# Mamba loop: GpSimd makes three of the four quarters' products with silu(z) and with dt times u, in place of VectorE

## The chip, the cores and the metric

The kernel runs on one core of a Trainium2 chip. The time is device time of one execution in microseconds. The core has TensorE (PE in the rows), VectorE (DVE), ScalarE (ACT), GpSimd (POOL) and SyncE (SP), each with its own instruction queue, which runs in order; semaphores tie the queues together.

## The reference

A two-layer decoder over x of 4 x 256 tokens of width 256, all f32: layer 0 is a Mamba block, a cross attention and a feed-forward block with a Hadamard-rotated W2; layer 1 a fast-weight (TTT) block, a cross attention with rotary positions and a mixture of 16 experts with 2 shared ones. After each block comes a residual sum and a layer norm. The change lies in the Mamba block (and in a wait of the expert block's end). For each of 512 channels and 16 states, with xz = x W_in, u = silu(conv(xz_u) + b), z the other half, dt = softplus(u W_x,dt W_dt + b_dt), B and C also from u W_x:

```
h[t] = exp(dt[t] * A[state]) * h[t-1] + (dt[t] * u[t]) * B[t, state]     (h = 0 ahead of each sequence)
y[t] = sum over states of h[t] * C[t, state] + D * u[t]
out  = (y * silu(z)) W_out,   then  x = layernorm(x + out)
```

The expert block's last step adds two routed rows, each times its weight, to every token, and a layer norm follows.

## The kernel before

Channels lie on the 128 partitions, in four blocks (m = 0 to 3), and all 1024 tokens along the free dimension. The Mamba loop works on quarters: `quarter(buffer, k)` is two channel blocks by 512 tokens (two sequences), 128x1024 f32 elements in two stretches of 512. It has 64 steps (`STEPS`), 16 states for each of four quarters; `it` is the step, `k = it // 16` the quarter, `st = it % 16` the state. Below, "step 4 of quarter 1" means st = 4, k = 1, and softplus work at step 4 of quarter k prepares quarter k + 1.

In a step, ScalarE makes the decay exp(dt * A) by two exponentials (`decay`, L1078). The input term dt*u*B comes in one of two ways. For two steps of three (`on_act`, it % 3 != 0) ScalarE multiplies turned DTU by a column of B (`term`, four instructions, L1089), and TensorE transposes the result into PSUM (`turn_term`, eight transposes, L566). For the third step TensorE spreads a row of B over the partitions in bank 6 (`spread_b`, L546) and VectorE multiplies it with DTU (`input_term`, L1483). VectorE scans along time (L1510) into H, which has two buffers. GpSimd multiplies H with C (L1978) into HC, three buffers; SyncE fetches C's rows (L430, four buffers). TensorE sums HC over the 16 states with an identity matmul into banks 4 and 5 (`sum_y`, L538), three steps behind. A scan waits for the GpSimd product of two steps before, since it overwrites that H; GpSimd waits for the sum of three steps before. Decays and terms alternate between two buffers in SBUF and four banks in PSUM.

Three pieces of work come once a quarter, between the steps, and stand in each engine's queue where the loop's `if st == ...` puts them:

- st = 2: `gate_y` of the quarter before, on VectorE: two instructions read banks 4 and 5 and add D * u (L1492), which frees the banks for the next sums (`y_used`), and one multiplies by silu(z) in place (L1496). At the same st, ScalarE's `softplus` makes Abs, Exp and Ln of the coming quarter (L1047 to L1051), with a table load before and after the Ln.
- st = 4: `softplus_out` of the coming quarter, on VectorE: four instructions that end in dt (L1458, L1460, L1462, L1466), then dt times u into DTU (L1468), then a memset (L1471) that puts a huge dt on the first token of each sequence, so that its decay is 0; it signals `dt_ready`.
- st = 8 and 9: `turn_dtu`, TensorE turns DTU over in two halves of four transposes through bank 7 (L556), and ScalarE copies each half to SBUF (`turned`, L1060). The second half waits for the copy of the first.

The order in each queue is written out by hand. After step 63, `gate_y(3)` runs, and TensorE waits for the four `y_ready` and multiplies with W_out.

At the kernel's end SyncE loads the routed rows, one DMA for each of eight token tiles (L465). VectorE adds them to X (L1872, two for each tile), takes the tile's statistics (L1876, L1878), aggregates four tiles at a time (L1881), takes the inverse root, normalises and hands the tiles to the stores (L468); it does so in two groups, tiles 0 to 3 and 4 to 7.

Of the kernel before, what the change touches and what calls it, by code (L numbers as in the profile page):

```python
# [14 lines left out]
ALU = mybir.AluOpType  # L15
# [6 lines left out]
NT = T // P  # L22
# [118 lines left out]
def quarter(buffer, k):  # L141
# [5 lines left out]
    bc_copied bc_out turned_ps turned_copied tb_ready dbt_ps hc_ready y_used hc_summed bc_ready dbu_ready b_ps  y_ready out_ps p_ready sc_ps p_normed  # L147
# [11 lines left out]
def decoder(nc: bass.Bass, dram, out: bass.AP):  # L159
    with ExitStack() as ctx:  # L160
        def sem(name):
            return ctx.enter_context(nc.semaphore(name))
# [239 lines left out]
        yy_in = [sem(f"yy_in{n}") for n in range(NT)]  # L402
# [6 lines left out]
        def _(sp):  # L409
# [54 lines left out]
            for i in range(NT):  # L464
                sp.dma_start(YY6[:, :, i, :], yy[:, :, i, :]).then_inc(yy_in[i], 16)  # L465
# [7 lines left out]
        def _(pe):  # L473
# [11 lines left out]
            def mamba():  # L485
# [93 lines left out]
                for it in range(STEPS):  # L579
                    k, st = it // NS, it % NS  # L580
                    if it + 1 < STEPS and not on_act(it + 1):
                        spread_b(it + 1)
                    if on_act(it):
                        turn_term(it)
                    if st in (8, 9) and k + 1 < 4:
                        turn_dtu(k + 1, st - 8)
                    if it >= 3:
                        sum_y(it - 3)
# [413 lines left out]
        def _(act):  # L1002
# [7 lines left out]
            def mamba():  # L1010
# [95 lines left out]
                for it in range(STEPS):  # L1106
# [7 lines left out]
                    if st in (8, 9) and k + 1 < 4:  # L1114
                        turned(k + 1, st - 8)
# [218 lines left out]
        def _(dve):  # L1334
            steps = [0]

            def step(instruction):
                steps[0] += 1
                instruction.then_inc(S["dve_step"], 1)
# [94 lines left out]
            def mamba():  # L1434
# [19 lines left out]
                def softplus_out(k):  # L1454
# [11 lines left out]
                    step(dve.tensor_tensor(dt, spz, dt, ALU.add))  # L1466
                    settle()
                    step(dve.tensor_tensor(dtu, dt, quarter(U, k), ALU.mult))  # L1468
                    settle()

                    dve.memset(dt.rearrange("p m (b t) -> p m b t", b=2)[:, :, :, 0:1], STEP0_DT).then_inc(S["dt_ready"], 1)  # L1471
# [14 lines left out]
                def gate_y(k):  # L1486
# [8 lines left out]
                    dve.wait_ge(S["y_used"], k + 1)  # L1495
                    dve.tensor_tensor(y, y, quarter(ZS, k), ALU.mult).then_inc(S["y_ready"], 1)  # L1496

                input_term(0)
                for it in range(STEPS):
# [15 lines left out]
                    if st == 4 and k + 1 < 4:  # L1515
                        softplus_out(k + 1)
                gate_y(3)
# [229 lines left out]
            def experts():  # L1747
# [119 lines left out]
                for lo, hi in ((0, 4), (4, NT)):  # L1867
                    for i in range(lo, hi):
                        dve.wait_ge(yy_in[i], 16)
# [43 lines left out]
        def _(pool):  # L1913
# [58 lines left out]
            def mamba():  # L1972
                for it in range(STEPS):
                    pool.wait_ge(S["h_ready"], it + 1)
                    pool.wait_ge(c_in[it % 4], 16 * (it // 4 + 1))
                    if it >= 3:
# [4 lines left out]
                        .then_inc(S["hc_ready"], 1)  # L1981

# [179 lines left out]
```

## Time and profile before

| what | before |
|---|---|
| device time, median of 3 runs | 1273.41 us |
| lowest and highest of the runs | 1265.42, 1277.29 us |
| the profiled execution's own time | 1274.35 us |
| its span | 1272.4 us |
| TensorE busy | 1047.5 us (82%) |
| VectorE busy | 793.4 us (62%) |
| ScalarE busy | 614.8 us (48%) |
| GpSimd busy | 468.0 us (37%) |
| Mamba loop, first to last scan | 67.67 to 291.5 us |

The span runs from the first to the last instruction of the profiled execution; its time is measured from outside and has 2 us around the span. An engine is busy while one of its instructions runs, so the shares don't add up to 100%, and a busy engine need not be the one that others wait for. In the timeline rows "x2" means that two instructions of the same kind, back to back, share a row and the duration is of both together. TensorE's matmul times are modelled, and it can overlap neighbours.

### The profile page before, as it was taken

How to read it: one execution, taken by the hardware profiler on the slowest of the kernel's cores; microseconds unless marked ns; L12 is line 12 of the kernel's file. 1: busy time of each engine (PE TensorE's matmuls, PEld its weight loads, DVE VectorE, ACT ScalarE, POOL GpSimd, SP SyncE). 2: the span in 40 equal slices, each digit the busy share in tenths (PEclk: the TensorE clock that was granted, in tenths of full speed). 3: DMA queues.
4: the chain of work that ended last, by engine and by line, in shares of the span. 5: the costliest groups of instructions: out<-in, count | busy, mean ns of one | idle time of the engine just before them, and what ended most of it. 6: DMA issues, size and time to landing. Idle time of an engine off the chain costs nothing.

```text
span 1272.4 us, 13786 instructions
## 1 busy us (share of the span) xinstructions
PE 1047.5 (82%) x4166; PEld 643.7 (51%) x4166; DVE 793.4 (62%) x1825; ACT 614.8 (48%) x1580; POOL 468.0 (37%) x705
## 2 busy tenths in 40 slices
PE   7858696897778999767998999899998999986770
PEld 3334343455444448443565656565666566755650
DVE  5369999985787124795665757674767566351326
ACT  3486687860544320324665466636664566211220
POOL 0037575771053300124123441425242431145771
PEclk9978898999888999877998999999999999988996
DMA  6112231320980000000000000000000000007563
GB/s 237 38 41 74 59 93 63 93 75 1 359 245 1 0 1 3 28 1 1 1 1 1 1 1 1 1 1 1 1 1 1 1 1 1 1 30 245 186 184 101
DMA packets 34584, 69.04 MB, mean 54 GB/s; under 512 B 3688, under 2 KB 21100, under 8 KB 33744
## 3 DMA queue, kind: packets, MB, share of 16 engines
q1 hardware_dynamic: 29776, 51.77, 12.6%
q0 software_dynamic: 4736, 16.40, 4.0%
q8 instruction: 34, 0.56, 0.2%
q14 instruction: 38, 0.31, 0.1%
HBM read 58.69 MB, written 17.72 MB: 60 GB/s over the span
## 4 chain that ended last, share of the span: by engine, by line
PE 37%; DVE 20%; ACT 10%; POOL 7%; issue 7%; DMA 1%; SPq 0%; DVEq 0%; POOLq 0%; ACTq 0%
PE psum L673 4%; PE psum L783 4%; PE psum L882 4%; PE psum L859 4%; PE psum L963 3%; PE psum L817 3%; DVE arena L1709 3%; PE psum L807 2%; ACT arena L1269 2%; POOL arena L1978 2%; ACT arena L1126 2%; PE psum L681 2%; PE psum L872 2%; DVE arena L1720 2%; DVE arena L1549 2%
## 5 line engine op out<-in xcount | busy, mean ns | idle before, releaser
L1978 POOL TENSOR_TENSOR arena<-arena 128x1024 f32<-128x1024 f32 x64 | 151.2, 2372 | 141.6 <-DVE arena L1510 136.4
L2020 POOL TENSOR_TENSOR arena<-arena 128x512 f32<-128x512 f32 x48 | 52.7, 1099 | 265.6 <-DVE arena L1688 265.3
L1709 DVE TENSOR_REDUCE arena<-psum 128x1 f32<-128x512 f32 x128 | 87.9, 686 | 99.0 <-PE psum L859 55.8
L538 PE MATMUL psum<-arena 128*128 128x512 f32 x256 | 126.0, 627 | 12.6 <-POOL arena L1978 6.7
L882 PE MATMUL psum<-arena 128*128 128x256 f32 x512 | 124.0, 384 | 5.6 <-ACT arena L1284 5.6
L859 PE MATMUL psum<-arena 128*128 128x512 f32 x256 | 125.3, 615 | 2.7 <-ACT arena L1243 2.7
L882 PEld LDWEIGHTS psum<-arena 128*128 128x128 f32 x512 | 97.8, 192 | 46.4 <-issue 27.1
L1510 DVE TENSOR_TENSOR_SCAN arena<-arena,psum 128x1024 f32<-128x1024 f32 x42 | 95.5, 2277 | 22.0 <-PE psum L566 10.6
L1284 ACT ACTIVATE arena<-psum 128x512 f32<-128x512 f32 x128 | 73.5, 596 | 60.8 <-PE psum L872 60.0
L1269 ACT ACTIVATE arena<-psum,arena 128x512 f32<-128x512 f32 x128 | 98.6, 782 | 5.6 <-DVE arena L1711 5.6
L872 PE MATMUL psum<-arena 128*128 128x128 f32 x512 | 77.1, 282 | 26.5 <-DVE arena L1720 23.5
L783 PE MATMUL psum<-arena 128*128 128x512 f32 x192 | 93.9, 616 | 1.8 <-DVE arena L1741 1.8
L872 PEld LDWEIGHTS psum<-arena 128*128 128x128 f32 x512 | 58.3, 143 | 54.4 <-DVE arena L1720 38.9
L566 PE MATMUL psum<-arena 128*128 128x128 f32 x336 | 51.0, 301 | 36.8 <-ACT arena L1089 22.9
L538 PEld LDWEIGHTS psum<-arena 128*128 128x128 f32 x256 | 47.9, 203 | 58.1 <-issue 43.5
L1213 ACT ACTIVATE arena<-psum 128x512 f32<-128x512 f32 x48 | 28.5, 594 | 98.8 <-PE psum L783 98.8
L566 PEld LDWEIGHTS psum<-arena 128*128 128x128 f32 x336 | 42.7, 156 | 64.7 <-ACT arena L1089 41.7
L1089 ACT ACTIVATE arena<-arena 128x256 f32<-128x256 f32 x168 | 71.1, 495 | 0.0
L1682 DVE TENSOR_TENSOR arena<-arena 128x512 f32<-128x512 f32 x48 | 33.8, 703 | 59.1 <-ACT arena L1213 59.1
L1720 DVE TENSOR_SCALAR arena<-arena 128x512 f32<-128x512 f32 x128 | 63.6, 497 | 4.6
L1126 ACT ACTIVATE arena<-psum,arena 128x256 f32<-128x256 f32 x64 | 29.9, 478 | 75.1 <-DVE arena L1535 75.1
L859 PEld LDWEIGHTS psum<-arena 128*128 128x128 f32 x256 | 45.7, 198 | 38.5 <-issue 34.8
(271 smaller groups left out, 2121.1 us busy)
## 6 DMA issues: line engine op xcount, KB each, us to landing
arena<-bc_rows SPq DMA_DIRECT2D x64, 256.0 KB, 3.1
experts_of<-in_moe SPq DMA_DIRECT2D x3, 2048.0 KB, 23.9
arena<-in_attn SPq DMA_DIRECT2D x1, 5408.0 KB, 23.6
rows_of<-arena SPq DMA_DIRECT2D x1, 3983.5 KB, 41.6
arena<-in_ffn SPq DMA_DIRECT2D x1, 3136.0 KB, 10.5
arena<-in_in SPq DMA_DIRECT2D x4, 512.0 KB, 6.0
arena<-in_ctx SPq DMA_DIRECT2D x1, 2048.0 KB, 15.2
arena<-rows_to SPq DMA_DIRECT2D x8, 256.0 KB, 4.8
```

Of the source, the lines that this page charges most:

```text
L538: mm = pe.matmul(bank(4 + j), ident, HC[:, it % 3, j * HALF:(j + 1) * HALF], start=(st == 0), stop=(st == NS - 1))
L566: mm = pe.transpose(psum[:, 2 * (it % 2) + j, t * P:(t + 1) * P], TB[i % 2][:, t, j * P:(j + 1) * P], ident)
L783: mm = pe.matmul(bank(7 if n >= EARLY else 6 + n % 2), src[:, k, i * P:(i + 1) * P], w[:, k, lo:lo + 512], start=(k == 0), stop=(k == KD - 1))
L859: mm = pe.matmul(bank(2 * (h % 2) + m), QTR[:, h, m * P:(m + 1) * P], KTR[:, h // 4, :], start=True, stop=True)
L872: mm = pe.transpose(psum[:, 4 + m, kt * P:(kt + 1) * P], PR5[:, h % 2, m, kt * P:(kt + 1) * P], ident)
L882: mm = pe.matmul(psum[:, 6, 0:L], V5[:, kt, (h // 4) * HD:(h // 4 + 1) * HD], PT5[:, kt, :], start=(kt == 0), stop=(kt == KT - 1))
L1269: act.activation(PR5[:, h % 2, m, :], bank(2 * (h % 2) + m), ACT.Exp, scale=q_rs[:, c:c + 1], bias=nbias[:, g % 4:g % 4 + 1], accum_out=ps ...
L1284: act.activation(PT5[:, :, m * P:(m + 1) * P], bank(4 + m).rearrange("p (k n) -> p k n", k=KT), ACT.Copy).then_inc(S["pt5_copied"], 1)
L1510: dve.tensor_tensor_scan(H[:, it % 2, :], decay, term, 0.0, ALU.mult, ALU.add).then_inc(S["h_ready"], 1)
L1709: step(dve.tensor_reduce(nmax[:, g % 4:g % 4 + 1], bank(2 * (h % 2) + m), AX.X, ALU.max, negate=True))
L1720: dve.tensor_scalar(PR5[:, h % 2, m, :], PR5[:, h % 2, m, :], rinv[:, g % 4:g % 4 + 1], None, ALU.mult)\
L1978: pool.tensor_tensor(HC[:, it % 3, :].rearrange("p (m t) -> p m t", m=2), H[:, it % 2, :].rearrange("p (m t) -> p m t", m=2), CB[:, it % 4 ...
```

## The change

- `softplus_out` ends, for quarters 1 to 3, with dt (a new semaphore `dt_summed`). GpSimd multiplies dt by u at its st = 5, behind that step's H times C, and signals `dtu_made`; VectorE's memset moves to st = 8, into the new `first_steps`. For quarter 0 everything stays on VectorE, ahead of the loop.
- `gate_y` of quarters 0 to 2 ends with `y_used`. GpSimd multiplies y by silu(z) at its st = 2 of the next quarter, behind that step's H times C. Quarter 3 stays on VectorE.
- `turn_dtu` and `turned` move from st = 8 and 9 to st = 10 and 11.
- The last loads signal two semaphores in place of eight: VectorE waits for all four loads of a group before its first tile.

```diff
-        yy_in = [sem(f"yy_in{n}") for n in range(NT)]
+        yy_in = [sem(f"yy_in{n}") for n in range(2)]
...
-                sp.dma_start(YY6[:, :, i, :], yy[:, :, i, :]).then_inc(yy_in[i], 16)
+                sp.dma_start(YY6[:, :, i, :], yy[:, :, i, :]).then_inc(yy_in[i // 4], 16)
...
-                    if st in (8, 9) and k + 1 < 4:
-                        turn_dtu(k + 1, st - 8)
+                    if st in (10, 11) and k + 1 < 4:
+                        turn_dtu(k + 1, st - 10)
...
-                    if st in (8, 9) and k + 1 < 4:
-                        turned(k + 1, st - 8)
+                    if st in (10, 11) and k + 1 < 4:
+                        turned(k + 1, st - 10)
...
-                    step(dve.tensor_tensor(dt, spz, dt, ALU.add))
-                    settle()
-                    step(dve.tensor_tensor(dtu, dt, quarter(U, k), ALU.mult))
-                    settle()
-
+                    dve.tensor_tensor(dt, spz, dt, ALU.add).then_inc(S["dt_summed"], 1)
+                    if k == 0:
+                        dve.wait_ge(S["dt_summed"], 1)
+                        step(dve.tensor_tensor(dtu, dt, quarter(U, k), ALU.mult))
+                        settle()
+                        first_steps(k)
+
+                def first_steps(k):
+                    if k > 0:
+                        dve.wait_ge(S["dtu_made"], k)
+                    dt = quarter(DT, k)
                     dve.memset(dt.rearrange("p m (b t) -> p m b t", b=2)[:, :, :, 0:1], STEP0_DT).then_inc(S["dt_ready"], 1)
...
-                    dve.wait_ge(S["y_used"], k + 1)
-                    dve.tensor_tensor(y, y, quarter(ZS, k), ALU.mult).then_inc(S["y_ready"], 1)
+                    if k == 3:
+                        dve.wait_ge(S["y_used"], k + 1)
+                        dve.wait_ge(S["y_ready"], k)
+                        dve.tensor_tensor(y, y, quarter(ZS, k), ALU.mult).then_inc(S["y_ready"], 1)
...
                     if st == 4 and k + 1 < 4:
                         softplus_out(k + 1)
+                    if st == 8 and k + 1 < 4:
+                        first_steps(k + 1)
...
-                        dve.wait_ge(yy_in[i], 16)
+                        dve.wait_ge(yy_in[i // 4], 64)
...
+                    k, st = it // NS, it % NS
+                    if k > 0 and st == 2:
+                        pool.wait_ge(S["y_used"], k)
+                        y = quarter(YS, k - 1)
+                        pool.tensor_tensor(y, y, quarter(ZS, k - 1), ALU.mult).then_inc(S["y_ready"], 1)
+                    if st == 5 and k + 1 < 4:
+                        pool.wait_ge(S["dt_summed"], k + 2)
+                        pool.tensor_tensor(quarter(DTU, k + 1), quarter(DT, k + 1), quarter(U, k + 1), ALU.mult)\
+                            .then_inc(S["dtu_made"], 1)
```

## Rows read from the trace of the kernel before

**Rows 1.** Busy time by stretch (us, then each engine's busy us and instructions, clock, DMA).

```profile
64.00:300.00 236.00, 179.08 (x649) 97.07 (x649) 203.94 (x118) 170.50 (x320) 151.23 (x64) 0.89 0.22 67
```

**Rows 2.** Timeline (start us, us, engine, line, count, idle before), quiet stretch, quarter 0.

```profile
117.54 2.29 DVE L1510 TENSOR_TENSOR_SCAN arena<-psum,arena 128x1024 f32<-128x1024 f32 x1
...
117.62 1.69 ACT L1089 ACTIVATE arena<-arena 128x256 f32<-128x256 f32 x4
...
118.11 1.89 PE L538 MATMUL psum<-arena 128*128 128x512 f32 x4
...
119.91 4.68 POOL L1978 TENSOR_TENSOR arena<-arena 128x1024 f32<-128x1024 f32 x2 [1.12 <-DVE arena L1510]
...
120.05 1.04 PE L566 MATMUL psum<-arena 128*128 128x128 f32 x8
...
122.41 2.29 DVE L1510 TENSOR_TENSOR_SCAN arena<-arena,psum 128x1024 f32<-128x1024 f32 x1 [0.40 <-POOL arena L1978]
...
125.90 2.29 DVE L1510 TENSOR_TENSOR_SCAN arena<-psum,arena 128x1024 f32<-128x1024 f32 x1
```

**Rows 3.** GpSimd's H times C: count, ns min/median/max, first and last start.

```profile
L1978 POOL TENSOR_TENSOR arena<-arena x64: 2342/2362/2722, 70.0 to 291.6; 128x1024 f32<-128x1024 f32 x64
```

**Rows 4.** Timeline, step 4 of quarter 0: VectorE's softplus arithmetic, then the next scan.

```profile
88.68 2.72 POOL L1978 TENSOR_TENSOR arena<-arena 128x1024 f32<-128x1024 f32 x1 [3.78 <-DVE arena L1510]
...
89.23 3.26 DVE L1460 TENSOR_TENSOR arena<-arena 128x1024 f32<-128x1024 f32 x1
...
94.99 1.23 DVE L1468 TENSOR_TENSOR arena<-arena 128x1024 f32<-128x1024 f32 x1
...
96.36 2.29 DVE L1510 TENSOR_TENSOR_SCAN arena<-arena,psum 128x1024 f32<-128x1024 f32 x1
```

**Rows 5.** Timeline, turning of DTU: ScalarE's copy, TensorE, late scans of quarters 1, 2.

```profile
163.92 0.57 ACT L1060 ACTIVATE arena<-psum 128x512 f32<-128x512 f32 x1
...
164.64 0.63 PE L556 MATMUL psum<-arena 128*128 128x128 f32 x4 [1.30 <-ACT arena L1060]
...
168.18 2.29 DVE L1510 TENSOR_TENSOR_SCAN arena<-arena,psum 128x1024 f32<-128x1024 f32 x1 [1.60 <-PE psum L566]
...
222.18 2.29 DVE L1510 TENSOR_TENSOR_SCAN arena<-arena,psum 128x1024 f32<-128x1024 f32 x1 [2.09 <-PE psum L566]
```

**Rows 6.** Timeline, step 2 of quarter 1: product with silu(z), second scan behind it.

```profile
137.87 2.19 DVE L1496 TENSOR_TENSOR arena<-arena 128x1024 f32<-128x1024 f32 x1
...
143.34 2.29 DVE L1510 TENSOR_TENSOR_SCAN arena<-arena,psum 128x1024 f32<-128x1024 f32 x1 [1.08 <-ACT arena L1078]
```

**Rows 7.** Timeline, step 2 of quarter 2: product, ScalarE's decay, second scan behind it.

```profile
194.17 2.35 DVE L1496 TENSOR_TENSOR arena<-arena 128x1024 f32<-128x1024 f32 x1
...
197.32 1.30 ACT L1078 ACTIVATE psum<-arena 128x512 f32<-128x512 f32 x2
...
199.91 2.29 DVE L1510 TENSOR_TENSOR_SCAN arena<-psum,arena 128x1024 f32<-128x1024 f32 x1
```

**Rows 8.** Timeline, step 2 of quarter 3: TensorE's sum of y, second scan behind.

```profile
252.10 3.75 PE L538 MATMUL psum<-arena 128*128 128x512 f32 x4 [4.50 <-POOL arena L1978]
...
257.65 2.29 DVE L1510 TENSOR_TENSOR_SCAN arena<-arena,psum 128x1024 f32<-128x1024 f32 x1 [2.24 <-issue]
```

**Rows 9.** The end: timeline of SyncE and VectorE; last, time to landing of loads 3, 4.

```profile
1247.87 3.95 SPq L465 DMA_DIRECT2D arena<-rows_to  x8
...
1250.71 2.11 DVE L1872 SCALAR_TENSOR_TENSOR arena<-arena 128x256 f32<-128x256 f32 x4 [6.30 <-DMA arena<-rows_to]
...
1256.24 0.38 DVE L1881 BATCH_NORM_AGGREGATE arena<-arena 128x2 f32<-128x6 f32 x4
...
1260.31 2.11 DVE L1872 SCALAR_TENSOR_TENSOR arena<-arena 128x256 f32<-128x256 f32 x4
...
1265.60 0.38 DVE L1881 BATCH_NORM_AGGREGATE arena<-arena 128x2 f32<-128x6 f32 x4
...
DMA to landing us min/median/max: 4.5/4.6/4.7
```

More of the change, by code:

```diff
@@ L146 @@
     x_added x_ready stored xt_ready xt_ps xs_copied proj_ps u_ready z_ready dbl_ps dt_ps dtr_copied spz_ready
-    bc_copied bc_out turned_ps turned_copied tb_ready dbt_ps hc_ready y_used hc_summed bc_ready dbu_ready b_ps  y_ready out_ps p_ready sc_ps p_normed
+    bc_copied bc_out turned_ps turned_copied tb_ready dt_summed dtu_made dbt_ps hc_ready y_used hc_summed bc_ready dbu_ready b_ps  y_ready out_ps p_ready sc_ps p_normed
     pt_copied pt_ps bf_ready had_ps w2h_ready hid_ready up_ps q4_copied q4_ps q4_ready qt4_copied qt4_ps gh_ready
```

## The prediction

> **What bounds the kernel now.** I read the page's head first, for the busy time of each engine; these are means over very different stages. The change touches the Mamba loop and the very end, so I next read the busy times of the loop's stretch: from 64 to 300 us VectorE is busy for 203.9 of 236.0 us, GpSimd for 151.2, ScalarE for 170.5 [rows 1]. VectorE looks like the bound, but the timeline of a quiet stretch says more [rows 2]. Three steps take 8.36 us (117.54 to 125.90). In them VectorE does three scans (2.29 each, 2.2 apart when back to back) and one input product (1.2: 122.41 to 125.90, less the scan), about 8.0 us; the rest is a wait of 0.40 for GpSimd. The order is fixed by a chain: scan, GpSimd's product H times C (2.34), the scan two steps on, input product, scan. GpSimd's 64 products take 2.36 us each by their median [rows 3], 7.1 of 8.36 us, so it has some 1.3 us to spare per three steps. A product inserted on GpSimd is longer than that.
>
> The quiet stretches are broken at three places of each of the quarters, and these decide what the change is worth: step 2 (the quarter before is gated by silu(z) while ScalarE does its softplus functions), step 4 (VectorE's softplus arithmetic, ending in dt times u) and steps 8 to 11 (TensorE turns the new DTU over).
>
> **Step 4: dt times u leaves VectorE.** In the first of the three, the product starts at 94.99, and the next scan, whose inputs have long been there, at 96.36 [rows 4]. Without product and memset in front of it the scan starts 1.37 us sooner; 3 x 1.37 = 4.1 us. The memset (0.06 us, with its gap some 0.1) comes back at step 8: 0.3 in all if nothing covers it, 0 if a wait does; I take 0.2. Its wait for GpSimd's product is long met by then, so nothing queues behind it. The 3.26 us of the second softplus instruction stay: it runs beside GpSimd's H times C [rows 4], and that product is not moved.
>
> **What it costs on GpSimd.** The trace has no such product there; the nearest rows are H times C, the same 128x1024 f32 in two blocks of 512: 2.34 to 2.72 us, median 2.36 [rows 3]. I take 2.36 and keep 2.34 and 2.72 as ends. It stands behind the H times C of step 5. From the start of that step's scan (2.29), H times C runs to 4.7 us, the new product to 7.1, H times C of step 6 to 9.5. A scan waits for the H times C of two steps before, so the scan of step 8 can't start before 9.6. Otherwise it would start after three scans of 2.2 and an input product of 1.3, that is 7.9 us, in quarter 2; after 0.4 more for GpSimd, 8.3, in quarter 1; and after about 9.1 in quarter 0, where TensorE's transposes come late. So it is 0.5, 1.3 and 1.7 us late in quarters 0, 1 and 2.
>
> **Steps 8 to 11: turning DTU.** Before, the turning at steps 8 and 9 makes scans wait. The second turning waits 1.30 us for ScalarE's copy of the first, since bank 7 is single and the copy stands behind ScalarE's exponentials and terms; TensorE's queue stands still, the transposes of the next term come late, and a scan starts 1.60 us late in quarter 1 and 2.09 in quarter 2 [rows 5]. The turning is moved by two steps, with the same eight transposes and two copies a quarter; no other queue is passed. Steps 8 to 10 are freed of it, and there GpSimd's lateness is won back: the two overlap, and don't add. But the same wait comes again where a term stands in front of the copy, in quarters 1 and 2. In quarter 1 ScalarE comes to step 10 with the exponentials (1.3), a term (1.69) and the copy (0.6), then TensorE has the second turning (0.6), a sum of y (1.89) and the transposes (1.04): with gaps 6.8 to 7.1 us behind the scan of step 9 [rows 2, 5, 7]. The scan of step 12 is otherwise due 6.0 behind it, so it is 1.0 late, and that of step 13 up to 1.4. In quarter 0 the copy has no term in front of it, and I count 0.3.
>
> Of the 1.37 us won at step 5 there is left, once the loop is quiet again, 1.0 in quarter 0 and 0.2 each in quarters 1 and 2. That is 1.4 of 4.1, less 0.2 for the memsets: **1.2 us**. Bounds: each new product shown in full, 4.1 - 3 x 2.36 = -3.0; or all kept and the old waits gone too, 4.1 + 1.60 + 2.09 = 7.8.
>
> **Step 2: the product with silu(z) leaves VectorE.** Here the cover differs by quarter.
> - Quarter 1: the product takes 2.19, ends at about 140.0, and the second scan behind it starts at 143.34 after 1.08 of waiting for ScalarE's decay, which stands behind the softplus functions [rows 6]. ScalarE's chain takes nothing from this product. The scan in between starts sooner, the one at 143.34 does not: worth 0.
> - Quarter 2: product 194.17 to 196.52. ScalarE's decay for the second scan behind it starts at 197.32 and takes 1.30, so that scan can start at about 198.7, and it starts at 199.91 [rows 7]: 1.2 gained, then ScalarE is last.
> - Quarter 3: the scan behind starts sooner, the next one at 257.65, when its term is in PSUM, at the end of TensorE's chain that starts at 252.10, when the bank of y is read out [rows 8]. The change leaves that read on VectorE: worth 0.
>
> Together **1.2 us** (0 to 1.2). GpSimd's product here delays H times C of step 3 by 2.36; what needs that first is the scan of step 5, behind all the waits named, so it costs nothing. If ScalarE were quick there, that cover would be gone and it would cost 1 us. On its engine nothing but H times C queues behind the wait for y, and SyncE's loads of C follow H times C with four buffers.
>
> The Trainium skill, page "SBUF — State Buffer", section "SBUF: two separate sides", says that VectorE instructions with two SBUF inputs and GpSimd instructions shut each other out of a shared port pair for the whole length of one. The trace agrees: 2.19 and 2.35 us beside H times C on GpSimd [rows 6, 7], where the same form took 1.23 with GpSimd idle [rows 4]. The scan has only one SBUF input and took 2.29 beside GpSimd's products [rows 2], so neither by rule nor by row do the moved products lengthen it.
>
> **The end of the kernel.** The diff also replaces eight semaphores of the last loads by two, of four loads each. VectorE now starts on the first tile when its load has landed, at 1250.71, and works into the landing of the others. After the change it must have all four. The fourth is issued at 1247.87 + 3 x 0.48 and lands 4.7 us later, about 1254.0 [rows 9]. From first instruction to aggregation the first group takes 1256.24 - 1250.71 = 5.53 us, with waits; the second, whose tiles all lie there, 1265.60 - 1260.31 = 5.29. So the aggregation comes at 1254.05 + 5.29 = 1259.3 in place of 1256.24: **3.1 us later**, and all behind it is a chain on VectorE up to the last store. Bounds 2.7 to 3.5, by the spread of a landing. The second group's loads land long before they are used: nothing.
>
> **The sum.** -1.2 - 1.2 + 3.1 = +0.7 us against the profiled execution's own 1274.35, so 1275.0 there; that execution lies 0.9 above the median of the runs shown, so 1274.1 for a median. The forecast is no measurable change. A measurement of this kernel tells about 1% from none: its own three runs lie between 1265.42 and 1277.29.
>
> **The rivals.**
> 1. *The change pays as its title says, the old waits vanish* (chance 0.17). With the turning two steps away from the softplus, TensorE's and ScalarE's queues have caught up and copies come at once: 1.60 + 2.09 less the usual 0.4 each is 2.9 us on top of 3.9 and 1.2, so -8.0 + 3.1 = -4.9: 1268.5. For it: the old waits are in the trace. Against: the single bank and the order on ScalarE, which stay.
> 2. *GpSimd sets the pace behind each insert: slower* (0.17). Place: between H times C of steps 5 and 6. If its spare 1.3 us per three steps don't take the product up, each shows in full: 3 x 2.36 - 3.9 - 1.2 = +2.0, with the end +5.1: 1278.5. It decides from the point at which the scans of steps 8 to 13 wait for GpSimd and not TensorE. For it: in the quiet stretch the scan waits for GpSimd already [rows 2]. Against: ends on the chain are set once, and it can catch up.
> 3. *The end costs nothing* (0.08): the first four loads land together, or the first late. Then -2.4: 1271.0. Against: in the trace the fourth lands 3.3 us after the first tile is taken up.
> 4. *The port pair* (0.06): with GpSimd carrying a backlog out of step 2, VectorE's two-input softplus instructions of step 4 wait behind it once more, 2 x 2.36 = 4.7; +0.7 + 4.7: 1278.8. For it: 3.26 in place of 1.23, behind a product begun at 88.68 [rows 4]. Against: GpSimd's wait for the late scans leaves it idle before step 4. The Trainium skill's page "SBUF — State Buffer", section "SBUF: two separate sides", has the rule that whichever starts first keeps the pair.
>
> **How the numbers follow.** The forecast has 0.52. The likeliest time is 1274.1. Rivals reach from 1268.5 to 1278.8; the spread of runs adds one or two us on either side: 1267 to 1280. All cases lie within 12.7 us of before; what is left for over 1% either way is what I have not seen: 0.04 faster, 0.92 within, 0.04 slower. Even all VectorE time removed, 4.1 + 2.19 + 2.35 + 1.2 = 9.8, is under 1%.
>
> **What would show it.** Right: VectorE's scan right behind the softplus add; GpSimd products of about 2.4 us behind H times C of steps 2 and 5, scans not longer; the scans after step 8 of quarters 1 and 2 waiting on GpSimd, and at steps 12 and 13 on TensorE; last scan about 2.4 us sooner; in the end one wait for all four loads, then 5.3 us to the aggregation. Wrong: a scan of step 20 (quarter 1) that comes sooner than ScalarE allows, a VectorE two-input instruction stretched beyond 3.3 us, or the aggregation less than 2 us later against the last store by GpSimd.

## The result, and the profile after

Over 22 runs each, the changed kernel takes 1277.03 us by its median (1269.77 to 1283.72), the kernel before 1270.44 (1265.42 to 1278.26). The ratio is 1.0047, with a 95% interval of 1.0025 to 1.0068: 3 to 9 us slower, by less than 1%. The forecast was 1274.1, no measurable change, in a range of 1267 to 1280. The profiled execution of the changed kernel itself took 1273.23 us, 1.1 less than that of the kernel before. Its page (span; busy time, share and count by engine) shows VectorE relieved by 9 us and GpSimd burdened by 15; TensorE's busy time is 4 us lower:

```profile
span 1271.4 us, 13787 instructions
...
PE 1043.2 (82%) x4166; PEld 637.6 (50%) x4166; DVE 784.5 (62%) x1819; ACT 614.9 (48%) x1580; POOL 482.7 (38%) x711
```

Single executions lie up to 8 us from their median, so the stages have to be read one by one. One source of this scatter is in the traces: from about 505 to 1055 us, where the kernels are the same, the stretch from TensorE's last matmul of L681 to its last of L783 takes 549.8 to 553.0 us in six of the fourteen traces of this study and 556.0 to 557.6 in the other eight (549.8 in the changed kernel's, 556.0 in that of the kernel before); why it has two lengths stays open.

For the change itself I read two lengths from each trace. The **loop** is the time from the first scan's start to the last one's: 289.25 - 67.67 = 221.58 us before, 288.02 - 66.61 = 221.41 after. The **end stretch** runs from the issue of the first of the last eight loads to the first aggregation: 1256.24 - 1247.87 = 8.37 us before [rows 9], 1254.91 - 1242.74 = 12.17 after. So the loop, from which 2.4 us should have gone, is 0.2 shorter, and the end is 3.8 us longer in place of 3.1. Together that is +3.6 us, at the lower side of the interval. The first scan comes 1.1 us sooner than before and the stages between loop and end are 3.9 us shorter in this one execution, although the change touches neither.

The loop of a kernel repeats better than its time. The run e1 below has the loop of the kernel before, and takes 221.91 us for it in an execution of 1279.71 us; the kernel before took 221.58 in one of 1274.35.

**The loop, scan by scan.** The table gives how far a scan of the changed kernel lies from the same scan before, each counted from its own first scan; negative is sooner.

| scan (step of quarter) | predicted | measured | what it waits for now |
|---|---|---|---|
| 5 (5 of 0) | -1.37 | -1.50 | nothing |
| 8 (8 of 0) | -0.9 | -1.13 | GpSimd, 1.52 |
| 14 (14 of 0) | -1.0 | -1.36 | |
| 20 (4 of 1) | nothing gained | nothing gained (-1.23) | TensorE, 3.43, and ScalarE |
| 24 (8 of 1) | 1.3 lost again | 1.15 lost again | GpSimd, 1.23 |
| 26 (10 of 1) | lateness won back | won back (-2.78) | |
| 29 (13 of 1) | up to 1.4 lost | 2.75 lost (-0.02) | TensorE's transposes |
| 36 (4 of 2) | 1.2 gained | 1.26 gained (-1.27) | ScalarE |
| 40 (8 of 2) | 1.7 lost again | 1.63 lost again | GpSimd, 1.55 |
| 41 (9 of 2) | lateness won back | won back (-3.16) | |
| 44 (12 of 2) | 1.2 lost | 3.25 lost (+0.09) | TensorE's transposes, 3.64 |
| 52 (4 of 3) | nothing gained | nothing gained (+0.04) | TensorE's transposes |
| 63, the last | -2.4 | -0.17 | |

VectorE's timeline at step 4 of quarter 0 and behind (start, duration, engine, line, operation, count, idle time before and what ended it) shows the scan right behind the last softplus instruction, the wait for GpSimd at step 8, and the memset there:

```profile
92.66 1.23 DVE L1466 TENSOR_TENSOR arena<-arena 128x1024 f32<-128x1024 f32 x1
...
93.80 2.28 DVE L1518 TENSOR_TENSOR_SCAN arena<-arena,psum 128x1024 f32<-128x1024 f32 x1
...
103.28 2.29 DVE L1518 TENSOR_TENSOR_SCAN arena<-arena,psum 128x1024 f32<-128x1024 f32 x1 [1.52 <-POOL arena L1988]
...
106.64 0.06 DVE L1477 MEMSET arena<- 128x4 f32 x1
```

[rows 4] had the product at 94.99 between the two and the next scan 1.37 behind it. GpSimd's timeline has the new product between its own of steps 5 and 6, at the price taken from its neighbour in [rows 3], 2.36 us:

```profile
96.16 2.37 POOL L1988 TENSOR_TENSOR arena<-arena 128x1024 f32<-128x1024 f32 x1 [5.82 <-DVE arena L1518]
...
98.48 2.36 POOL L1999 TENSOR_TENSOR arena<-arena 128x1024 f32<-128x1024 f32 x1
...
100.79 4.68 POOL L1988 TENSOR_TENSOR arena<-arena 128x1024 f32<-128x1024 f32 x2
```

No scan got longer beside it. The waits of the scans over the whole loop (line waited for, us in total, times, longest) have grown; before, the transposes made scans wait for 10.6 us and GpSimd for 4.3:

```profile
DVE arena L1518 <- PE psum L566: 18.5, 8, 3.9
...
DVE arena L1518 <- POOL arena L1988: 8.5, 14, 1.6
```

Part of that is only VectorE waiting where it had a product to make: the 3.43 and 3.45 us at step 4 of quarters 1 and 3. The new waits that cost time are at step 12 of quarters 1 and 2, 2.51 and 3.64 us. This is the turning in quarter 1, all engines (L556 turns a half, L1060 copies it, L1078 makes a decay, L538 sums y, L566 transposes the terms):

```profile
162.88 0.60 PE L556 MATMUL psum<-arena 128*128 128x128 f32 x4
...
164.13 1.30 ACT L1078 ACTIVATE psum<-arena 128x512 f32<-128x512 f32 x2 [2.66 <-DVE arena L1518]
...
166.96 0.57 ACT L1060 ACTIVATE arena<-psum 128x512 f32<-128x512 f32 x1
...
167.68 1.09 PE L556 MATMUL psum<-arena 128*128 128x128 f32 x4 [2.48 <-ACT arena L1060]
...
168.56 3.11 PE L538 MATMUL psum<-arena 128*128 128x512 f32 x4
...
171.51 1.03 PE L566 MATMUL psum<-arena 128*128 128x128 f32 x8
...
172.64 2.29 DVE L1518 TENSOR_TENSOR_SCAN arena<-arena,psum 128x1024 f32<-128x1024 f32 x1 [2.51 <-PE psum L566]
```

The first half is turned from 162.88 on, in 0.60 us. ScalarE stands idle then, for 2.66 us, until a scan lets it start the exponentials of its step at 164.13, and it gets to its copy only at 166.96, behind them and the term. TensorE stands 2.48 us for it, where it stood 1.30 in [rows 5]. And the sum of y behind it takes 3.11 us, not 1.89 as at the same place before:

```profile
165.11 1.89 PE L538 MATMUL psum<-arena 128*128 128x512 f32 x4
```

The stretches (busy us by engine PE, PEld, DVE, ACT, POOL, then the granted clock) say why:

```profile
164.00:165.40 1.40, 1.20 (x3) 0.19 (x1) 1.15 (x2) 1.27 (x3) 1.40 (x2) 1.00 0.14 47
...
165.40:167.60 2.20, 0.00 (x0) 0.00 (x0) 2.20 (x2) 2.20 (x7) 2.01 (x2) 1.00 0.36 122
...
167.60:170.00 2.40, 2.32 (x6) 1.59 (x7) 2.31 (x2) 2.40 (x6) 1.48 (x1) 0.50 0.28 102
```

The clock was granted in full during the 2.2 us in which TensorE did nothing, and at half, 1.2 of 2.4 GHz, in the 2.4 us behind it. Before, behind the shorter wait, it stayed at 1.00 (164.6 to 170 us). The Trainium skill, page "TensorE: Matmul & The Clock Gate", section "Part 1: The HAM clock gate", says that the clock has just these two levels and goes down after the array has been idle; the rows agree on both. In quarter 2 the same happens: the clock averages 0.72 from 224.3 to 227.4 us and 0.61 from there to 229.5, the eight transposes at 227.82 take 1.64 us in place of 1.04, and the scan comes 3.64 us after the one before has ended:

```profile
224.34 0.63 PE L556 MATMUL psum<-arena 128*128 128x128 f32 x4 [2.30 <-ACT arena L1060]
...
224.81 2.79 PE L538 MATMUL psum<-arena 128*128 128x512 f32 x4
...
229.56 2.29 DVE L1518 TENSOR_TENSOR_SCAN arena<-arena,psum 128x1024 f32<-128x1024 f32 x1 [3.64 <-PE psum L566]
```

The late scan of quarter 2 in the kernel before, at 222.18 [rows 5], had another cause than that of quarter 1. TensorE came to its second half there without a wait. It was late because its clock was at 0.50 from 215 to 219 us, behind its stop of 7.60 us at step 4:

```profile
215.26 1.97 PE L566 MATMUL psum<-arena 128*128 128x128 f32 x8 [7.60 <-ACT arena L1089]
...
217.88 3.12 PE L538 MATMUL psum<-arena 128*128 128x512 f32 x4
...
221.93 0.60 PE L556 MATMUL psum<-arena 128*128 128x128 f32 x4
```

**Step 2 of the quarters.** The scan behind the gate starts sooner, as predicted, and the one behind that shows what was ahead of it: ScalarE and TensorE in quarter 1, ScalarE in quarter 2, TensorE in quarter 3.

```profile
135.34 2.28 DVE L1518 TENSOR_TENSOR_SCAN arena<-arena,psum 128x1024 f32<-128x1024 f32 x1
...
141.05 2.29 DVE L1518 TENSOR_TENSOR_SCAN arena<-arena,psum 128x1024 f32<-128x1024 f32 x1 [3.43 <-PE psum L566]
...
197.58 2.29 DVE L1518 TENSOR_TENSOR_SCAN arena<-psum,arena 128x1024 f32<-128x1024 f32 x1 [1.20 <-ACT psum L1078]
...
256.63 2.29 DVE L1518 TENSOR_TENSOR_SCAN arena<-arena,psum 128x1024 f32<-128x1024 f32 x1 [3.45 <-PE psum L566]
```

The counterparts are 143.34 [rows 6], 199.91 [rows 7] and 257.65 [rows 8].

**The end** of the changed kernel, SyncE and VectorE:

```profile
1242.74 3.94 SPq L465 DMA_DIRECT2D arena<-rows_to  x8
...
1249.61 2.12 DVE L1882 SCALAR_TENSOR_TENSOR arena<-arena 128x256 f32<-128x256 f32 x4 [10.37 <-DMA arena<-rows_to]
...
1254.91 0.38 DVE L1891 BATCH_NORM_AGGREGATE arena<-arena 128x2 f32<-128x6 f32 x4
...
1258.97 2.11 DVE L1882 SCALAR_TENSOR_TENSOR arena<-arena 128x256 f32<-128x256 f32 x4
...
1264.26 0.38 DVE L1891 BATCH_NORM_AGGREGATE arena<-arena 128x2 f32<-128x6 f32 x4
```

VectorE now starts 6.87 us after the first issue, where it started 2.84 us after it, and then needs 5.30 us to the aggregation, as the second group does (1258.97 to 1264.26: 5.29). The fourth load took 5.4 us to land, not 4.7 [rows 9].

### The profile page after: what moved, and what is told of

Same layout as the page of the kernel before. It is cut to its first block, busy times and chain, and to the rows that moved or that the text cites. A ratio compares the mean times of both kernels' runs of the same rounds, so it can differ in the third digit from the quotient of the medians.

```text
span 1271.4 us, 13787 instructions
## 1 busy us (share of the span) xinstructions
PE 1043.2 (82%) x4166; PEld 637.6 (50%) x4166; DVE 784.5 (62%) x1819; ACT 614.9 (48%) x1580; POOL 482.7 (38%) x711
## 4 chain that ended last, share of the span: by engine, by line
PE 35%; DVE 19%; ACT 9%; issue 7%; POOL 6%; DMA 1%; SPq 0%; DVEq 0%; POOLq 0%; ACTq 0%
PE psum L673 4%; PE psum L783 4%; PE psum L882 4%; PE psum L859 4%; PE psum L963 3%; PE psum L817 3%; DVE arena L1719 3%; PE psum L807 2%; ACT arena L1269 2%; PE psum L681 2%; ACT arena L1126 2%; DVE arena L1730 2%; PE psum L872 2%; DVE arena L1559 2%; POOL rows_of L2076 1%
## 5 line engine op out<-in xcount | busy, mean ns | idle before, releaser
L538 PE MATMUL psum<-arena 128*128 128x512 f32 x256 | 129.2, 640 | 13.3 <-POOL arena L1988 7.4
L783 PE MATMUL psum<-arena 128*128 128x512 f32 x192 | 92.8, 609 | 1.8 <-DVE arena L1751 1.8
L538 PEld LDWEIGHTS psum<-arena 128*128 128x128 f32 x256 | 48.8, 207 | 60.8 <-issue 45.4
L566 PE MATMUL psum<-arena 128*128 128x128 f32 x336 | 50.4, 299 | 29.8 <-ACT arena L1089 20.1
L566 PEld LDWEIGHTS psum<-arena 128*128 128x128 f32 x336 | 42.2, 155 | 58.1 <-ACT arena L1089 38.6
```

The costliest lines, as they stand in the source:

```text
L538: mm = pe.matmul(bank(4 + j), ident, HC[:, it % 3, j * HALF:(j + 1) * HALF], start=(st == 0), stop=(st == NS - 1))
L566: mm = pe.transpose(psum[:, 2 * (it % 2) + j, t * P:(t + 1) * P], TB[i % 2][:, t, j * P:(j + 1) * P], ident)
L783: mm = pe.matmul(bank(7 if n >= EARLY else 6 + n % 2), src[:, k, i * P:(i + 1) * P], w[:, k, lo:lo + 512], start=(k == 0), stop=(k == KD - 1))
```

## Experiments

Each ratio is against the kernel before in runs on the same chip; the loop and the end stretch are read from each run's own trace, one execution. A copy (`turned`) always moves with its turning (`turn_dtu`), except in e11 and e12.

### The end alone, and the end undone

```diff
# e1_four_loads: the kernel before, two semaphores, as in the change
-                        dve.wait_ge(yy_in[i], 16)
+                        dve.wait_ge(yy_in[i // 4], 64)
# e2_own_loads: the changed kernel, five semaphores: load i signals yy_in[min(i, 4)]
-                        dve.wait_ge(yy_in[i // 4], 64)
+                        dve.wait_ge(yy_in[min(i, 4)], 16 if i < 4 else 64)
```

> The kernel before with one part of the change alone: the last eight loads signal two semaphores, and VectorE waits for four loads before its first tile. Theory (the end costs 3.8 us, as the changed kernel's trace shows: from the first of these loads' issue to the first aggregation 12.2 us in place of 8.4): the stretch becomes 11.5 to 12.5 us, the loop keeps its 221.6 us from first to last scan, and the time rises by 3 to 4.5 us, ratio 1.0025 to 1.0035. Rival (the end costs nothing, the changed kernel's +5.9 us comes from the loop or from elsewhere): the stretch stays near 8.4 us and the ratio near 1.000.

> The changed kernel with a semaphore of its own for each of the first four loads again, and one for the last four together (eight and the loop's two new ones together are more than the semaphores left). Theory: the stretch from the first issue to the first aggregation falls back to 8.2 to 8.8 us, the loop stays at 221.4 us, and the time is that of the kernel before within 1 us, ratio 0.998 to 1.001. Rival (something else in the changed kernel costs the 5.9 us): ratio about 1.004 to 1.005 in spite of the short stretch.

With the four-load wait alone the ratio is 1.0023 (1.0002 to 1.0044), loop 221.91 us, end stretch 11.61 us. With own semaphores for the first four loads in the changed kernel it is 0.9996 (0.9974 to 1.0019), loop 221.14, end stretch 8.30. SyncE's first issue, VectorE's first instruction and the aggregation, of the one and the other:

```profile
1250.02 3.94 SPq L465 DMA_DIRECT2D arena<-rows_to  x8
...
1256.33 2.12 DVE L1872 SCALAR_TENSOR_TENSOR arena<-arena 128x256 f32<-128x256 f32 x4 [9.78 <-DMA arena<-rows_to]
...
1261.63 0.38 DVE L1881 BATCH_NORM_AGGREGATE arena<-arena 128x2 f32<-128x6 f32 x4
```

```profile
1243.57 3.94 SPq L465 DMA_DIRECT2D arena<-rows_to  x8
...
1246.48 2.12 DVE L1882 SCALAR_TENSOR_TENSOR arena<-arena 128x256 f32<-128x256 f32 x4 [6.40 <-DMA arena<-rows_to]
...
1251.87 0.38 DVE L1891 BATCH_NORM_AGGREGATE arena<-arena 128x2 f32<-128x6 f32 x4
```

The end's cost is shown from both sides: 3.2 us added by the edit alone, 3.9 removed by its undoing. The rest of the changed kernel, with both products moved, is then worth nothing that can be measured. One semaphore is enough for the second group, whose loads have long landed when they are asked for. "Own semaphores" below means these five.

### Where the turning stands

```diff
# e3: st in (8, 9);  e4: st in (9, 12), both in the changed kernel
# e5: st in (10, 12), own semaphores for the first loads
-                    if st in (10, 11) and k + 1 < 4:
+                    if st in (10, 12) and k + 1 < 4:
# e6: st in (8, 10), own semaphores, and TensorE waits for the product itself
-                    pe.wait_ge(S["dt_ready"], k + 1)
+                    if k == 0:
+                        pe.wait_ge(S["dt_ready"], 1)
+                    else:
+                        pe.wait_ge(S["dtu_made"], k)
```

> The changed kernel with the turning of DTU back at steps 8 and 9; the products stay on GpSimd. Theory (the loop's gain is eaten at steps 10 to 13, where TensorE waits 2.3 to 2.5 us for ScalarE's copy and its clock is 0.5 for the next sum of y): at 8 and 9 the wait before the second turning is again near 1.3 us, the waits of 2.51 and 3.64 us of the scans of step 12 go, GpSimd's late product and the late transposes fall on the same steps, and the loop from first to last scan takes 216 to 219 us in place of 221.4. Rival (GpSimd's inserts are the loss, the turning only shows it): the loop stays at 221 us or more.

> The changed kernel with the two halves of the turning at steps 9 and 12 in place of 10 and 11, so that ScalarE's copy of the first is long done when TensorE comes to the second. Theory (the wait for the copy and the low clock behind it are the loss): TensorE's waits of 2.3 to 2.5 us before the second turning vanish, its clock stays 1.0 in these steps, the scans wait at most 0.6 us there, and the loop takes 214.5 to 217 us. Rival (GpSimd, with 14 us more of products, sets the pace): scans wait for GpSimd for 1 to 2 us more than before in each quarter and the loop takes 219 us or more.

Both missed. At 8 and 9 the loop takes 234.31 us, ratio 1.0138 (1.0107 to 1.017); at 9 and 12 it takes 221.18, ratio 1.0043 (1.0023 to 1.0063). My theory had left out a wait. VectorE's memset, now at step 8, is what signals that DTU may be turned, though the turning doesn't read what it writes. TensorE works ahead of VectorE, comes to its step 8 long before, and everything behind it in its queue stands:

```profile
106.27 0.06 DVE L1477 MEMSET arena<- 128x4 f32 x1
...
106.40 1.11 PE L556 MATMUL psum<-arena 128*128 128x128 f32 x4 [5.96 <-DVE arena L1477]
...
107.31 3.62 PE L538 MATMUL psum<-arena 128*128 128x512 f32 x4
...
114.75 2.29 DVE L1518 TENSOR_TENSOR_SCAN arena<-arena,psum 128x1024 f32<-128x1024 f32 x1 [6.05 <-PE psum L566]
```

The memset is VectorE's, the 5.96 us of waiting TensorE's, and the sum of y behind it takes 3.62 us at the low clock. The scan of step 10 starts after a wait of 6.05 us. So the move to steps 10 and 11 was needed as long as the memset signals the turning. In the run with 9 and 12 the scans of step 10 waited 3.81 and 3.02 us in the same way in quarters 0 and 1, but in no quarter did the scan of step 12 lose anything: the first hint that the spacing was right. The next two keep it and avoid the memset in two ways.

> The changed kernel with an own semaphore for each of the first four last loads, and the halves of the turning at steps 10 and 12 in place of 10 and 11. The run with 9 and 12 lost 3.8 and 3.0 us at the scans of steps 10, since its first half came before the memset of step 8 that TensorE waits for; in quarter 2, where it came late enough, the scan of step 12 lost nothing. Theory (the copy between two turnings one step apart, and the low clock behind that wait, eat the gain): the waits of 2.4 and 3.6 us at the scans of step 12 go, and the loop takes 215 to 217 us in place of 221.1; time 4 to 7 us below the kernel before, ratio 0.9945 to 0.997. Rival (GpSimd's inserts set the pace and something else takes the place of the wait): loop 219 us or more, ratio 0.999 or above.

> As before, with the halves at steps 8 and 10, and TensorE waiting for GpSimd's product itself in place of the memset behind it, which the turning doesn't read. Theory: with the memset's wait gone the 4 to 6 us losses at the scans of steps 10, 26 and 41 of the run with turning at 8 and 9 are gone too, there is no wait for a copy, and the loop takes 215 to 217.5 us. Rival (the losses of the 8 and 9 run come from TensorE's extra work falling together with GpSimd's late products, not from the memset): the scans of steps 9 to 10 start 2 us or more late, loop 220 us or more.

Loop 214.83 us, ratio 0.9972 (0.9947 to 0.9997), and loop 215.29 us, ratio 0.9973 (0.995 to 0.9995). In the first, scans 26 to 34 keep their 2.90 us, where the changed kernel falls back to nothing at 29, and scan 44 lies 5.56 us ahead. Against the changed kernel with the same end (221.14 us) one step of spacing is worth 6.3 us, 5.4 of them at scan 44. In the second run the first half stands at step 8 as in e3, and the scan of step 10 loses nothing; with the wait of 5.96 us above, that shows that the losses at 8 and 9 came from the memset's signal, not from too much work on TensorE. The times fell by less than the loops did: 3.6 and 3.4 us by the ratios, 6.8 and 6.3 by the loops. For the first, 4 to 7 us of time had been expected, and 6.8 us is just outside the interval; its profiled execution was one of its fastest (1263.44 us, median 1270.93), with the short middle stretch.

### Only ScalarE's copy moved

```diff
# e11: changed kernel, own semaphores, turning at 10 and 11
+                    if st in (10, 11) and k + 1 < 4:
+                        turned(k + 1, st - 10)
                     if it + 1 < STEPS:
                         decay(it + 1)
                     if it + 2 < STEPS and on_act(it + 2):
                         term(it + 2)
...
-                    if st in (10, 11) and k + 1 < 4:
-                        turned(k + 1, st - 10)
```

> The changed kernel with own semaphores for the loads and the turning at steps 10 and 11 as in the change, and only ScalarE's copy of a turned half moved ahead of the exponentials and the term of its step. The same instructions on all engines. Theory (the copy waits behind up to 3 us of exponentials and term, TensorE stands 2.2 to 2.5 us before the second half and finds its clock at 0.5 for the sum and transposes behind it): TensorE's wait before the second half falls below 1.3 us, its clock stays 1.0 there, the scans of step 12 lose less than 1 us, loop 215 to 218.5 us in place of 221.1. Rival (two turnings one step apart overload TensorE whatever ScalarE does): loop 220 us or more.

Loop 214.37 us, ratio 0.9913 (0.989 to 0.9937), the lowest of this study, below both kernels. The same stretch as above:

```profile
163.09 0.60 ACT L1060 ACTIVATE arena<-psum 128x512 f32<-128x512 f32 x1 [2.00 <-PE psum L556]
...
164.61 0.60 PE L556 MATMUL psum<-arena 128*128 128x128 f32 x4
...
165.04 1.89 PE L538 MATMUL psum<-arena 128*128 128x512 f32 x4
...
166.77 1.07 PE L566 MATMUL psum<-arena 128*128 128x128 f32 x8
...
169.66 2.26 DVE L1518 TENSOR_TENSOR_SCAN arena<-arena,psum 128x1024 f32<-128x1024 f32 x1
```

ScalarE stands 2.00 us for the turned half instead, which costs nothing; TensorE comes to the second half without a wait, its sum of y takes 1.89 us again, its transposes are done by 167.84, and the scan of step 12 starts at 169.66 without waiting. Nothing but the order of one queue differs from e2, and scan 44 comes 5.9 us sooner than there (6.05 us ahead of the kernel before, against 0.13). So the wait for the copy together with the low clock behind it is shown to be what the loop lost at steps 11 to 13. How the 5.9 us divide between wait and clock no run separates. The whole difference of the loops is 221.14 - 214.37 = 6.8 us; the other 0.9 comes at scan 52, from the clock's return described under the products below.

The median of this kernel is 11.3 us below that of the kernel before, of which the loop explains 7.2. It rests on four runs, and the kernel before, in the seven runs beside it, had a median of 1274.85 us, where its other medians are 1270.44 to 1272.02. In its one profiled execution the middle stretch has the short length, 551.1 us, 4.9 less than in the trace of the kernel before.

### The same repair without moving a product

```diff
# e7: the kernel before, turning at steps 8 and 10
-                    if st in (8, 9) and k + 1 < 4:
+                    if st in (8, 10) and k + 1 < 4:
# e12: the kernel before, steps 8 and 9, ScalarE's copy ahead of decay and term as in e11
```

> The kernel before with the halves of the turning at steps 8 and 10 in place of 8 and 9, and nothing else: no product moves. Theory: the waits for the copy are a loss of the kernel before as well (1.60 and 2.09 us late scans in quarters 1 and 2, of which 0.4 is there in every three steps), so the loop shortens from 221.6 to 218 to 220 us and the rest of a gain over it belongs to the moved products. Rival (all the gain of the other runs is the spacing): loop near 216 us. Rival (the waits of before don't come from the copy): loop stays at 221.6 us.

> The kernel before, no product moved, turning at steps 8 and 9, and only ScalarE's copy of a turned half ahead of the exponentials and the term of its step. Theory (the place of the copy is a gain of its own, about as large as spacing the turning, 3.2 us; the rest of the 7.2 us that the changed kernel wins with the copy first belongs to the products): loop 217.5 to 219 us in place of 221.6, time 2 to 4 us less, ratio 0.997 to 0.9985. Rival (the copy alone gives all): loop near 214.5 us, ratio near 0.991 to 0.994. Rival (ScalarE waiting for TensorE ahead of its exponentials delays scans): loop 221 us or more.

Loop 218.38 us with a ratio of 1.0008 (0.999 to 1.0026), and loop 217.93 with 0.9978 (0.9966 to 0.999). The loops agree with each other and with the theory: 3.2 and 3.7 us of the gain are the turning's own. The time of the first doesn't show it; 3.2 us less would be a ratio of 0.9975, outside its interval. Its profiled execution, with the short middle stretch (551.0 us), took 1267.82 us, its median is 1273.83. I take the loop lengths as shown and the time as unresolved there.

### Each product alone, and one product twice

```diff
# e8: e5 with y times silu(z) back on VectorE
# e9: the kernel before, turning at 8 and 10, own semaphores, y times silu(z) on GpSimd at st == 2
# e10: e5, and ahead of the product at st == 5
+                        pool.tensor_tensor(SPE.rearrange("p (m t) -> p m t", m=2), quarter(DT, k + 1), quarter(U, k + 1), ALU.mult)
```

> The kernel with the turning at steps 10 and 12 and own semaphores for the loads, with dt times u on GpSimd, but y times silu(z) back on VectorE in all quarters. By the prediction's steps the y product is worth 1.2 us, all of it in quarter 2 at the scan of step 4 (36), and 0 in quarters 1 and 3, where ScalarE's softplus functions and TensorE's sum of y stand ahead of the scan. Theory: loop 1.0 to 1.4 us longer than with turning at 10 and 12 and both products on GpSimd. Rival (each of the three counts): 4 to 5.8 us longer.

> Turning at steps 8 and 10, own semaphores for the loads; y times silu(z) on GpSimd, dt times u and the memset on VectorE at step 4 as in the kernel before. Against the kernel before with the turning at 8 and 10 (loop 218.4 us) only the y product is moved. Theory: worth 1.2 us at the scan of step 4 of quarter 2 and little else, as it was worth 2.1 us between the runs with and without it at turning 10 and 12: loop 216.3 to 217.4 us. Rival (GpSimd's product behind step 2 delays its products for the scans of step 5 and costs what VectorE gains): loop 218.4 us or more.

> The kernel with both products on GpSimd and the turning at steps 10 and 12, and GpSimd making dt times u twice in each of three quarters, the first time into a buffer that nothing reads then. It doubles the suspected cost, 2.3 us of GpSimd behind the product of step 5. Theory (GpSimd's insert shows in the scan of step 8, since its chain has no slack there): that scan is 2.3 us later in each of the three quarters; where TensorE or ScalarE stood ahead anyway, in quarters 1 and 2, part is won back by step 13: loop 214.8 + 3 to 7, so 218 to 222 us. Rival (GpSimd has slack of 1.3 us per three steps and takes it up): scan of step 8 at most 1 us later, loop below 217 us.

The three have one run each, so only their loops are read. *dt times u alone* has a loop of 216.89 us, 2.1 more than with both (e5), where 1.0 to 1.4 was expected, and 1.5 less than with none (e7). The difference to e5 is 1.25 us from scan 36 on, as the prediction has it, and 0.75 from scan 44 on, as e5 gives some of it back at scan 41. Another 1.3 appear at scan 52, where TensorE stood for 4.5 us in both runs; there the clock came back sooner in the run with both. The same stretch, 248 to 250 us, of the run with both products, then with one:

```profile
248.00:250.00 2.00, 2.00 (x12) 1.45 (x11) 0.80 (x1) 0.00 (x0) 1.59 (x1) 1.00 0.00 0
```

```profile
248.00:250.00 2.00, 2.00 (x8) 1.37 (x7) 0.55 (x1) 0.00 (x0) 0.84 (x1) 0.50 0.00 0
```

That part is not the product's worth: among the runs with both products, scan 52 loses 0.3 us against scan 51 in e4, e5, e10 and e11, and 0.9 to 1.2 us in the changed kernel, e2 and e6. *y times silu(z) alone* gives 218.08 us, only 0.3 less than none; I had expected 1.0 to 2.1. It gains its 1.23 at scan 36, gives half of it back at scan 41, which waits 1.96 for TensorE's transposes, and half of the rest at scans 52 and 53. A gain in one step is kept only as far as the next wait lets it through.

*dt times u made twice* has a loop of 221.94 us, 7.11 more than once, near three times 2.36, the length of the product. The scans of step 8 lose 2.31, 2.29 and 2.32 us more than in e5; 0.6 more at scan 20 and 0.5 less at scan 41 nearly cancel. VectorE's rows of quarter 0:

```profile
99.79 2.26 DVE L1518 TENSOR_TENSOR_SCAN arena<-arena,psum 128x1024 f32<-128x1024 f32 x1
...
105.89 2.29 DVE L1518 TENSOR_TENSOR_SCAN arena<-arena,psum 128x1024 f32<-128x1024 f32 x1 [3.84 <-POOL arena L1988]
```

The scan of step 8 waits 3.84 us for GpSimd instead of 1.52. GpSimd's 1.3 us of room per three steps did not take up any of the second product. The first one had used it up: it cost 0.4, 1.15 and 1.63 us at step 8, not 2.36. By the difference, GpSimd would otherwise have been done 2.0, 1.2 and 0.7 us before that scan could start.

## Why the prediction was right or wrong

The measured median lies in the range, and the change is within 1% as forecast. The interval excludes no change, though: the kernel is slower by 0.25 to 0.68%, and the forecast sum of +0.7 us was too small. By its steps:

- **Step 4, dt times u off VectorE.** Right: 1.50, 1.49 and 1.49 us where 1.37 was counted.
- **GpSimd's cost at step 8.** Right for the changed kernel: 0.4, 1.15 and 1.63 us lost where 0.5, 1.3 and 1.7 were predicted, and won back by steps 9 to 11 as said. Rival 2, that GpSimd's insert shows in full, is wrong for the first product and right for a second one (e10).
- **Steps 8 to 11, the turning. This step failed.** Its mechanism was right for quarters 1 and 2 (a copy behind a term, TensorE's queue standing, late transposes at steps 12 and 13), but its two terms, 1.2 us each, measured 2.75 and 3.25. The prediction took the second turning at 0.6 us, the sum of y at 1.89 and the transposes at 1.04. In quarter 1 they took 1.09, 3.11 and 1.03, in quarter 2 0.63, 2.79 and 1.64, since the clock fell behind waits of 2.48 and 2.30 us. The prediction has no term for the clock, though [rows 8] show the same sum at 3.75 us behind a stop of 4.50. It also put both late scans of [rows 5] down to the wait for the copy; that of quarter 2 came from the clock, as shown above. In quarter 0 it counted 0.3 us lost, and none was. Together the loop's gain of 2.4 us became 0.2. Moving the copy, without any other edit in the loop, gave 6.8 us (e11).
- **Step 2, y times silu(z) off VectorE.** Right in all three quarters: 0, 1.26, 0. That it costs nothing on GpSimd was right too.
- **The end.** Mechanism right; the term was 3.1 us, and 3.8 (e2: 3.9, e1: 3.2) was measured, in the changed kernel above the upper bound of 3.5. The landing of the fourth load was the part mis-sized.
- **Rival 4, the port pair.** Nothing of it: the second softplus instruction took 3.25, 1.23 and 3.27 us, as before.
- **Rival 1, the old waits vanish.** With both halves moved by two steps the waits of scans 26 and 41 went (0.25 us and nothing are left), but larger ones came at scans 28 and 44. With one half moved a step further (e5) or the copy moved (e11) those went too. Its -8.0 us for the loop is near the -6.8 and -7.2 measured there against the kernel before. The prediction named what stood against it, the single bank and ScalarE's order, and that was the point to mend.
- The sum read from the traces is -0.2 + 3.8 = +3.6 us, in the measured interval of 3 to 9. The medians are 6.6 us apart. The other 3 us are in no stage of these traces; a larger share of executions with the long middle stretch would give them, but no run shows it.

## What to carry to other kernels

When work leaves a busy engine, look for the next thing that queues behind a wait in the same steps, and read how long the engine at the wait will stand: here a TensorE that stood for 2.48 us lost another 1.2 us through its clock, and the cure was to hand a buffer back before the engine's other work, not to move more of it. Read a diff's side effects at the end of a kernel as carefully as its purpose: a coarser semaphore over four loads cost 3.8 us there, more than the 2.4 us that the loop was forecast to win. A signal should stand behind the last write that its waiters read, and not behind a later one that they don't.

## What the runs showed of the hardware

- TensorE's granted clock stayed at 1.00 behind a wait of 1.30 us (the kernel before), and was 0.50 behind one of 2.48 us at the same place (the changed kernel); the sum of y then took 3.11 us instead of 1.89. Behind a wait of 2.30 us in the next quarter it averaged 0.72 and then 0.61, and eight transposes took 1.64 us in place of 1.04.
- Behind a stop of TensorE of 4.5 us, at the same place of two kernels (e5 and e8) that give TensorE the same instructions there, the clock was back at 1.00 from 248 to 250 us in one and still at 0.50 in the other, which moved a scan by 1.3 us. A difference of that size behind a long stop of TensorE is no verdict on an edit.
- A GpSimd product of 128x1024 f32 from two SBUF tensors takes 2.36 us and doesn't lengthen VectorE's scans, which have one operand in PSUM: 2.26 to 2.29 us, as before.
- The fourth of eight loads of 256 KB, issued 0.47 us apart, landed 4.7 us after its issue in one execution and 5.4 in another.
